# Constants of three later stages moved to buffers of their own and loaded on ScalarE's queue during the embedding

## The chip, the cores and the metric

One core of one Trainium2 chip runs the whole network as one program. The metric is the device time of that program in microseconds: the median of several runs. Beside the runs there is one profiled execution, from which the trace comes.

The engines are named by what they do: TensorE (PE: matrix products, weight loads as PEld), VectorE (DVE), ScalarE (ACT), GpSimd (POOL) and SyncE (SP), which here only issues DMAs. A "q" behind a name (SPq, POOLq) is the engine's instruction queue: DMA issues, semaphore work, barriers.

## The reference, cut to what matters

A small vision network on a batch of 128 images of 3 x 224 x 224, all in float32:

```python
h = tokens(x)                                   # 8 x 8 patches of 28 x 28, a linear map to 128, class token: 65 tokens, times pos_embed
h = h + attention0(layernorm(h))                # keys and queries rotated, softplus scores with a triangular mask
h = h + mixture(layernorm(h))                   # a router, 16 experts of 128 -> 512 -> 128, and one shared expert
h = h + attention1(layernorm(h))                # two softmaxes, one of them in a band of width 12, mixed 2/3 to 1/3
h = h + peer(layernorm(h))                      # product keys: 8 heads, top 16 of 64 by two halves, 16 experts a head
```

Between the stages the state is 128 x 65 = 8320 rows of 128 numbers. Every stage has small constants: weights, biases, masks, rotation tables and an identity matrix for TensorE's transposes.

## The kernel before

`build` (L1821) calls five functions in order: `embed`, `attend0`, `mixture`, `attend1` and `peer`. They hand the rows on through DRAM (`h0` to `h3`). Each function allocates its own SBUF buffers, its own semaphores and one block with a program for each engine, written out by hand; waits on semaphores set the order. When a function is left, its buffers are given back, `semaphores` clears its semaphores (L29) and a barrier over all engines follows (L30). So no engine begins a stage before all have ended the one before.

`embed` works on 16 blocks of 8 images. For each block SyncE loads the pixels in three parts and a rest (L111, L112) into one of two buffers: the load for block n waits until TensorE is through with block n - 2 (`acc_done`). TensorE adds up 18 chunks of 128 pixels and a rest (L143, L146); the parts hold chunks 0 and 1, 2 to 7, and 8 to 17. VectorE adds the bias and multiplies with the positions (L174), TensorE turns the tokens of the block before (`turn`, L132), ScalarE copies them to SBUF (L159) and GpSimd issues the store to `h0` (L122). ScalarE's program is `paired`: block 0, block 1, then a loop over pairs. `turn` for block n waits for `tok_ready` of block n - 1, which ScalarE's copy sets.

`attend0` begins with eleven constant loads on SyncE (L246), all counted in one semaphore, `consts_in`, which GpSimd, TensorE and VectorE await in full (176) before their first use. Behind these loads SyncE issues the row loads (L251) of its 32 steps, four images each; the first three run ahead of the loop, each held until the rows before it are normalised. TensorE first folds two weight products (L306, L307), ScalarE loads its function table (L359) and copies them out (L361, L362), VectorE scales two constants (L393, L394) and waits for both; then the first statistics of a row tile (L192, L194) start the pipeline.

`attend1` has the same form: eight constants (L500), row loads (L506), a table load on ScalarE (L588), two scalings on VectorE (L630, L631), statistics (L192).

`peer` loads eight constants (L1291), then row tiles of 128 (L1296), 65 of them. VectorE's first instruction (L1645) waits for all eight constants and is followed by a chain of preparations: means taken out of the query weights, the bias split in three parts, the keys normalised with the help of ScalarE (L1532, L1534) and TensorE (L1436). Only after these does VectorE take the statistics of the first row tile (L1684).

`mixture` loads its own constants and is not part of this.

The constants of a stage in SyncE's program, here those of the second attention:

```python
for to, name in ((wq, "wq1"), (wk, "wk1"), (wo, "wo1"), (bqk, "b_qk1"), (rows1, "rows1"), (bound, "bound"),
                 (thirds, "thirds"), (ident, "ident")):
    sp.dma_start(to[:], d[name]).then_inc(s["consts_in"], 16)
```

Of the kernel before, what the change touches and what calls it, by code (L numbers as in the profile page):

```python
# [16 lines left out]
GB = 4  # L17
# [59 lines left out]
def embed(nc, d, dst):  # L77

# [6 lines left out]
    with ExitStack() as ctx:  # L85
# [15 lines left out]
        with nc.Block() as block:  # L101
# [99 lines left out]

def attend0(nc, d, src, dst, table, probs, xfT):

# [3 lines left out]
    with ExitStack() as ctx:  # L207
        def sb(name, shape, dt=F32):
            return ctx.enter_context(nc.sbuf_tensor("a0_" + name, shape, dt))
        wkq = sb("wkq", [D, 4, D])  # L210
        bkq = sb("bkq", [D, 4])
        wvT = sb("wvT", [D, D]); wp = sb("wp", [D, D]); bv = sb("bv", [D, T]); bp = sb("bp", [T, D])
        wvp = sb("wvp", [D, D]); bvp = sb("bvp", [T, D])
        gate_w = sb("gate_w", [D, E])
        cos = sb("cos", [D, T]); sin = sb("sin", [D, T]); tri = sb("tri", [T, T])
        ident = sb("ident", [P, P])
        x = sb("x", [T, GB, D]); xr = sb("xr", [T, GB, D]); xn = sb("xn", [T, GB, D])
# [10 lines left out]
        ps_T, ps_l, ps_v, ps_sc, ps_out = ps[:, 0, 0:W], ps[0:T, 0, W:W + GB * E], ps[0:T, 5, :], ps[0:T, 6, 0:W], ps[0:T, 7, :]  # L228
        s = ctx.enter_context(semaphores(nc, "a0_", """consts_in folded unfolded scaled ready x_in xr_in var1 rstd1 normed x_T x_Tc kq v kq_rot vv_ready sc abs_step exp_step sp_ln
             wei_raw wei_ready out xb_ready h_ready var2 rstd2 xf_ready xf_T xf_Tc logits l_sub l_exp pb_ready  # L230
# [10 lines left out]
        with nc.Block() as block:  # L241
            @block.sync
            def _(sp):
                for to, name in ((wkq, "w_kq"), (bkq, "b_kq"), (wvT, "wvT"), (wp, "wp"), (bv, "bv_cols"), (bp, "bp_rows"),
                                 (gate_w, "gate_w"), (cos, "cos"), (sin, "sin"), (tri, "tri"), (ident, "ident")):
                    sp.dma_start(to[:], d[name]).then_inc(s["consts_in"], 16)  # L246

                def load(n):
# [31 lines left out]
            @block.gpsimd  # L280
            def _(pool):
                nc.gpsimd.memset(eps[:, :], EPS)
                nc.gpsimd.memset(mhalf[:, :], -0.5).then_inc(s["ready"], 1)
                pool.wait_ge(s["ready"], 1)
                pool.wait_ge(s["consts_in"], 176)
# [104 lines left out]
            def _(v):  # L390
                v.wait_ge(s["consts_in"], 176)

# [72 lines left out]

def attend1(nc, d, src, dst):


    with ExitStack() as ctx:
        def sb(name, shape, dt=F32):  # L470
            return ctx.enter_context(nc.sbuf_tensor("a1_" + name, shape, dt))
        wq = sb("wq", [D, D]); wk = sb("wk", [D, D]); wo = sb("wo", [D, D]); bqk = sb("bqk", [D, 2])
        rows1 = sb("rows1", [T, 3, D])
        bound = sb("bound", [T, T]); thirds = sb("thirds", [T, 2, GB])
        ident = sb("ident", [P, P])
        x = sb("x", [T, GB, D]); xr = sb("xr", [T, GB, D]); xn = sb("xn", [T, GB, D]); xb = sb("xb", [T, GB, D]); xb2 = sb("xb2", [T, GB, D])
# [8 lines left out]
        ps_AT, ps_out = ps[0:T, 5, 0:W], ps[0:T, 6, :]  # L485
        s = ctx.enter_context(semaphores(nc, "a1_", """consts_in ready scaled x_in xr_in var1 rstd1 normed x_T x_Tc qk qk_c u u_c sc near_step max_step m_ready e_out
             recip_step third_step full_step A A_T A_Tc out xb_ready xb_moved res_ready var2 rstd2 y_ready beta_step gamma_step
# [7 lines left out]
        with nc.Block() as block:  # L495
            @block.sync
            def _(sp):
                for to, name in ((wq, "wq1"), (wk, "wk1"), (wo, "wo1"), (bqk, "b_qk1"), (rows1, "rows1"), (bound, "bound"),
                                 (thirds, "thirds"), (ident, "ident")):
                    sp.dma_start(to[:], d[name]).then_inc(s["consts_in"], 16)  # L500

                def body(i):
# [14 lines left out]
            def _(pool):  # L517
                nc.gpsimd.memset(eps[:, :], EPS)
                nc.gpsimd.memset(mhalf[:, :], -0.5).then_inc(s["ready"], 1)
                pool.wait_ge(s["ready"], 1)  # L520
                pool.wait_ge(s["consts_in"], 128)

# [23 lines left out]
            def _(pe):  # L546
                pe.wait_ge(s["consts_in"], 128)
                pe.wait_ge(s["scaled"], 1)
# [38 lines left out]
            def _(a):  # L587
                nc.scalar.preload_act_table_set("natural_log_exp_and_others")  # L588
                a.wait_ge(s["consts_in"], 128)
                a.wait_ge(s["scaled"], 1)  # L590
# [36 lines left out]
            def _(v):  # L627
                v.wait_ge(s["consts_in"], 128)

# [558 lines left out]

def peer(nc, d, src, dst):

# [17 lines left out]
    with ExitStack() as ctx:  # L1208
        def sb(name, shape, dt=F32):
            return ctx.enter_context(nc.sbuf_tensor("pr_" + name, shape, dt))  # L1210
        wq = sb("wq", [P, H * QD]); brow = sb("brow", [1, H * QD]); brest = sb("brest", [1, H * QD])
        bias3 = sb("bias3", [65, H * QD], BF16); ones3 = sb("ones3", [65, P], BF16)
        wmean = sb("wmean", [P, H]); bmean = sb("bmean", [1, H])
        gb = sb("gb", [P, 2])
        blk = sb("blk", [P, 4])
        down = sb("down", [P, HI, P]); up = sb("up", [P, HI, P])
        kpad = sb("kpad", [PK, 4, P]); ksq = sb("ksq", [PK, 4, P]); knorm = sb("knorm", [PK, 4]); kblk = sb("kblk", [P, 4 * PK])
        ident = sb("ident", [P, P])
        x = sb("x", [P, D]); xr = sb("xr", [P, D]); stats = sb("stats", [P, 6]); mv = sb("mv", [P, 2])
# [20 lines left out]
        ps_in, ps_k = ps[:, 7, :], ps[:, 7, 0:4 * PK]  # L1240
        S = ctx.enter_context(semaphores(nc, "pr_", """consts_in k_step k_norm k_root k_ready k_T k_blk x_in xr_in x_var x_rstd x_norm x_T x_Tc
             q_mm q_sq q_rough q_rstd q_norm q_T q_Tc q_sqT sims norms n_max n_rough n_rstd s_ready s_taken sv_ready si_ready sif_ready svs_ready one_ready
# [43 lines left out]
        with nc.Block() as block:  # L1286
            @block.sync
            def _(sp):
                for to, name in ((wq, "wq_peer"), (brow, "brow_peer"), (gb, "gb_peer"), (blk, "blk_ones"),
                                 (down, "down_cols"), (up, "up_rows"), (kpad, "keys_pad"), (ident, "ident")):  # L1290
                    sp.dma_start(to[:], d[name]).then_inc(S["consts_in"], 16)  # L1291

                def load(t):
# [138 lines left out]
            def _(pe):  # L1432
                pe.wait_ge(S["consts_in"], 128)
                pe.wait_ge(S["k_ready"], 1)
# [207 lines left out]
            def _(v):  # L1642
                v.wait_ge(S["consts_in"], 128)
                k = Steps(v, S["k_step"])
# [177 lines left out]
def build(nc, d, out):  # L1822
# [4 lines left out]
    places = scratch("places", [E_, HI * LO])  # L1827
    embed(nc, d, h0)
    attend0(nc, d, h0, h1, table, probs, xfT)
    mixture(nc, d, h1, table, probs, xfT, places, h2)  # L1830
    attend1(nc, d, h2, h3)
    peer(nc, d, h3, out)

# [13 lines left out]
```

## Time and profile before

| | us |
|---|---|
| median of 3 runs | 3571.57 |
| lowest and highest run | 3570.07, 3572.4 |
| the profiled execution | 3575.14 |
| its span, first to last instruction | 3573.5 |

| engine | busy us | share of the span |
|---|---|---|
| TensorE | 2256.8 | 63% |
| VectorE | 2621.2 | 73% |
| ScalarE | 1449.2 | 41% |
| GpSimd | 1704.6 | 48% |

The stages in the trace, by their first instruction: the embedding from the start, the first attention from 304.59, the mixture from 659.89, the second attention from 1200.97, the last stage from 1643.65 to the end. A busy share is a mean over all five. A timeline row gives an instruction's start, its time, its engine, its line and what it writes and reads, and in brackets how long the engine stood idle before it and what ended that. Rows of like instructions in a run are drawn together (x3). A DMA issue's time is that of the issue, not of the transfer; the transfer's end is seen in its first reader, or in the view of the DMA issues.

### The profile page before, as it was taken

To read this page: it belongs to the slowest core of one execution; us is meant where nothing else is said; L and a number is where in the kernel's file an instruction comes from. 1 tells how busy PE (TensorE), PEld (TensorE's weight loads), DVE (VectorE), ACT (ScalarE), POOL (GpSimd) and SP (SyncE) were. 2 spreads that over 40 slices of the span, in tenths; PEclk is the share of its full clock that TensorE was granted. 3 is DMA by queue.
4 is the path that set the end of the run, shared out by engine and by line. 5 is a ranking of instruction groups with operands and counts; after the bars stand their busy time and mean duration, and the time that the engine had idled before them with its cause. 6 is when DMAs were issued, how large, how long until landed. Compare 5 with 4: busy or idle time off the path is not lost.

```text
span 3573.5 us, 86637 instructions
## 1 busy us (share of the span) xinstructions
PE 2256.8 (63%) x25233; PEld 1725.1 (48%) x25233; DVE 2621.2 (73%) x18238; ACT 1449.2 (41%) x4282; POOL 1704.6 (48%) x4040
## 2 busy tenths in 40 slices
PE   9996777588676455553566555665566565566654
PEld 3443665478565344442444444444444444444443
DVE  0004999555111498885999999999999999999997
ACT  0001212131111233342655555555555555555554
POOL 0001444233588555553555555555555555555554
PEclk9998888697788655565555555555555555555555
DMA  8771222221233111010000000000000000000000
GB/s 326 292 293 46 67 69 69 69 67 55 51 69 74 28 32 31 27 31 24 8 7 7 7 7 7 7 7 7 8 7 7 7 7 7 7 7 7 7 8 7
DMA packets 164121, 166.69 MB, mean 47 GB/s; under 512 B 42981, under 2 KB 148759, under 8 KB 159961
## 3 DMA queue, kind: packets, MB, share of 16 engines
q1 hardware_dynamic: 146745, 147.99, 12.5%
q0 software_dynamic: 17312, 17.92, 2.5%
q8 instruction: 31, 0.51, 0.1%
q14 instruction: 33, 0.27, 0.0%
HBM read 130.64 MB, written 35.18 MB: 46 GB/s over the span
## 4 chain that ended last, share of the span: by engine, by line
POOL 16%; ACT 13%; PE 12%; DVE 6%; issue 5%; POOLq 1%; DMA 0%; SPq 0%; DVEq 0%; ACTq 0%
PE pr_ps L1461 6%; ACT pr_apart L1608 5%; POOL pr_gblk L1400 3%; ACT pr_oh_lo L1611 3%; ACT pr_q L1561 3%; PE pr_ps L1492 2%; PE pr_ps L1453 2%; POOL pr_fis L1344 2%; POOL pr_wgs L1344 2%; ACT pr_qT L1567 1%; POOL pr_fis L1354 1%; POOL pr_wgs L1362 1%; ACT pr_s L1577 1%; DVE pr_si L1709 1%; DVE pr_sw L1711 1%
## 5 line engine op out<-in xcount | busy, mean ns | idle before, releaser
L1492 PE MATMUL pr_ps<-pr_w_hi,pr_oh_lo 128*32 128x8 f16 x16640 | 269.0, 205 | 253.7 <-ACT pr_oh_lo L1611 233.7
L1492 PEld LDWEIGHTS pr_ps<-pr_w_hi,pr_oh_lo 128*32 128x32 f16 x16640 | 264.5, 158 | 268.2 <-issue 248.2
L1323 POOL TENSOR_TENSOR pr_nln<-pr_nrm 128x16 f32<-128x16 f32 x65 | 13.9, 214 | 635.0 <-ACT pr_nrm L1541 635.0
L1453 PE MATMUL pr_ps<-pr_ident,pr_q 128*128 128x128 f32 x260 | 72.2, 433 | 334.6 <-ACT pr_q L1561 334.6
L1461 PE MATMUL pr_ps<-pr_kblk,pr_qT 128*128 128x256 f32 x520 | 243.1, 647 | 56.4 <-ACT pr_qT L1567 56.4
L143 PE MATMUL em_ps<-em_x,em_w 128*128 128x512 f32 x576 | 254.6, 601 | 7.3 <-DMA em_x<-in_x_main 7.3
L1461 PEld LDWEIGHTS pr_ps<-pr_kblk,pr_qT 128*128 128x128 f32 x520 | 163.0, 329 | 118.1 <-ACT pr_qT L1567 82.5
L1453 PEld LDWEIGHTS pr_ps<-pr_ident,pr_q 128*128 128x128 f32 x260 | 46.5, 217 | 358.8 <-issue 332.2
L1766 DVE TENSOR_SCALAR pr_oh_lo<-pr_lo 128x256 f16<-128x256 uint16 x1560 | 218.7, 218 | 0.0
L1608 ACT ACTIVATE pr_apart<-pr_lo,pr_minus 128x256 f16<-128x256 uint16 x520 | 213.9, 502 | 0.0
L1709 DVE FIND_INDEX8 pr_si<-pr_sv,pr_s 128x8 uint32<-128x64 f32 x1040 | 203.5, 219 | 0.0
L1721 DVE FIND_INDEX8 pr_si<-pr_sv,pr_sw 128x8 uint32<-128x64 f32 x1040 | 203.4, 219 | 0.0
L174 DVE SCALAR_TENSOR_TENSOR em_tokT<-em_ps,em_bias,em_pos 128x512 f32<-128x512 f32 x16 | 12.0, 750 | 260.3 <-PE em_ps L132 251.9
L1711 DVE MATCH_REPLACE8 pr_sw<-pr_sv,pr_s 128x64 f32<-128x64 f32 x1040 | 202.8, 209 | 0.0
L1561 ACT ACTIVATE pr_q<-pr_ps,pr_hrstd 128x64 f32<-128x64 f32 x520 | 113.8, 330 | 174.2 <-POOL pr_hrstd L1327 174.2
L143 PEld LDWEIGHTS em_ps<-em_x,em_w 128*128 128x128 f32 x576 | 109.4, 192 | 141.6 <-issue 131.8
L1552 ACT ACTIVATE pr_qs<-pr_ps 128x64 f32<-128x64 f32 x520 | 107.9, 239 | 158.9 <-PE pr_ps L1447 158.9
L122 POOL DMA_DIRECT2D h<-em_tok x16 | 12.6, 785 | 286.4 <-ACT em_tok L159 286.4
L1400 POOL TENSOR_TENSOR pr_gblk<-pr_act,pr_wE 32x128 f32<-32x128 f32 x260 | 132.9, 511 | 28.7 <-DVE pr_wE L1777 9.8
L1446 PE MATMUL pr_ps<-pr_wq,pr_xT 128*128 128x512 f32 x130 | 129.2, 1097 | 26.2 <-ACT pr_xT L1547 26.2
L860 POOL DMA_INDIRECT h<-mx_y,mx_idx x80 | 129.8, 1623 | 23.3 <-issue 22.6
L1716 DVE MAX8 pr_sv<-pr_sw 128x8 f32<-128x64 f32 x1040 | 137.7, 209 | 2.8
(321 smaller groups left out, 7365.2 us busy)
## 6 DMA issues: line engine op xcount, KB each, us to landing
em_x<-in_x_main SPq DMA_DIRECT2D x16, 2560.0 KB, 13.5
em_x<-in_x_main SPq DMA_DIRECT2D x16, 1536.0 KB, 7.0
mx_w_e<-in_w_ffn SPq DMA_DIRECT2D x16, 578.0 KB, 3.9
a_x<-h SPq DMA_DIRECT2D x64, 130.0 KB
a_xr<-h SPq DMA_DIRECT2D x64, 130.0 KB
h<-a_h SPq DMA_DIRECT2D x64, 130.0 KB
em_x<-in_x_main SPq DMA_DIRECT2D x16, 512.0 KB, 3.8
h<-em_tok POOLq DMA_DIRECT2D x16, 260.0 KB, 10.0
```

Of the source, the lines that this page charges most:

```text
L143: nc.tensor.matmul(ps[:, k, :], w[:, c, :], x[:, k, c, :], start=(c == 0), stop=False)
L1344: both = lambda to, of, n: nc.gpsimd.tensor_tensor(v_[:, :, to:to + n], v_[:, :, to:to + n], more[:, :, of - SLOTS:of - SLOTS + n], ALU.add)
L1400: last = nc.gpsimd.tensor_tensor(gblk[r, :, g * TG:(g + 1) * TG], act[r, k, :, g * TG:(g + 1) * TG], wE[r, :, :].rearrange("p t a -> p a t ...
L1453: last = nc.tensor.transpose(ps_qT[:, j * P:(j + 1) * P], q[:, j * P:(j + 1) * P], ident[:, :])
L1461: last = nc.tensor.matmul(ps_s[:, j // 2, (j % 2) * 256:(j % 2 + 1) * 256], qT[:, j, :], kblk[:, :], start=True, stop=True)
L1492: last = nc.tensor.matmul(ps_w[g * 32:(g + 1) * 32, u * HI * SPLIT:(u + 1) * HI * SPLIT], oh_lo[:, :, c], w_hi[:, :, :, c].rearrange("p a ...
L1561: last = nc.scalar.activation(q[:, h * QD:(h + 1) * QD], ps_q[:, h * QD:(h + 1) * QD], ACT.Copy, scale=hrstd[:, h:h + 1])
L1608: last = nc.scalar.activation(apart[:, e - e0, :], lo[:, :], ACT.Abs, bias=minus[:, e:e + 1])
L1709: nc.vector.max_index(si[:, r, 0:8], sv[:, r, 0:8], s[:, r, :])
L1711: last = nc.vector.match_replace(sw[:, r, :], sv[:, r, 0:8], s[:, r, :], TAKEN)
L1721: last = nc.vector.max_index(si[:, r, 8:16], sv[:, r, 8:16], sw[:, r, :])
L1766: last = nc.vector.tensor_scalar(oh_lo[:, e, :], lo[:, :], float(e), None, ALU.is_equal)
```

## The change

A table `LATER` names, for three stages, a semaphore and the constants. `build` allocates one SBUF buffer for each name (the identity once, where each stage had its own) and three semaphores, `a0_in`, `a1_in` and `pr_in`, ahead of `embed`, and keeps them until after `peer`; they are then cleared with one more barrier. ScalarE issues the 25 loads in `embed`, between its copies of block 0 and of block 1. The loops at the head of SyncE's programs in `attend0`, `attend1` and `peer` go, and the engines wait for the new semaphores in place of `consts_in`. The constants are scaled and changed in place as before. `mixture` stays as it is. The total of the loads is about 1.8 MB.

```diff
+LATER = (("a0_in", ("ident", "w_kq", "b_kq", "wvT", "wp", "bv_cols", "bp_rows", "gate_w", "cos", "sin", "tri")),
+         ("a1_in", ("wq1", "wk1", "wo1", "b_qk1", "rows1", "bound", "thirds")),
+         ("pr_in", ("wq_peer", "brow_peer", "gb_peer", "blk_ones", "down_cols", "up_rows", "keys_pad")))
...
@@ embed, ScalarE
-                paired(a, body, BLOCKS)
+                body(0, 0)
+                for ready, names in LATER:
+                    for name in names:
+                        a.dma_start(held[name][:], d[name]).then_inc(held[ready], 16)
+                body(1, 1)
+                with a.Fori(1, BLOCKS // 2) as g:
+                    for k in range(2):
+                        body(2 * g + k, k)
...
@@ attend0, SyncE
-                for to, name in ((wkq, "w_kq"), (bkq, "b_kq"), (wvT, "wvT"), (wp, "wp"), (bv, "bv_cols"), (bp, "bp_rows"),
-                                 (gate_w, "gate_w"), (cos, "cos"), (sin, "sin"), (tri, "tri"), (ident, "ident")):
-                    sp.dma_start(to[:], d[name]).then_inc(s["consts_in"], 16)
...
@@ attend0, the other engines (attend1: 128 becomes 112 of a1_in; peer: 128 becomes 112 of pr_in)
-                pe.wait_ge(s["consts_in"], 176)
+                pe.wait_ge(held["a0_in"], 176)
...
@@ build
-    embed(nc, d, h0)
...
+    with ExitStack() as ctx:
+        held = {name: ctx.enter_context(nc.sbuf_tensor("of_" + name, list(d[name].shape), F32)) for _, names in LATER for name in names}
+        held.update(ctx.enter_context(semaphores(nc, "of_", "a0_in a1_in pr_in")))
+        embed(nc, d, h0, held)
...
```

## Rows read from the trace of the kernel before

**Rows 1.** The page's part 2: busy tenths in 40 slices of the span, VectorE.

```profile
DVE  0004999555111498885999999999999999999997
```

**Rows 2.** Timeline, start of the first attention: start us, us, instruction [idle before <-releaser].

```profile
304.59 0.34 SPq L246 DMA_DIRECT2D a_wkq<-in_w_kq  x1
...
304.60 1.28 ACT L359 ACT_TABLE_LOAD   x1 [6.58 <-PEq L30]
...
309.53 7.63 SPq L251 DMA_DIRECT2D a_x<-h  x2
...
311.03 0.80 PE L306 MATMUL a_ps<-a_wp,a_wvT 128*128 128x128 f32 x2 [16.95 <-DMA a_ident<-in_ident]
...
311.62 0.63 PE L307 MATMUL a_ps<-a_wp,a_bv 128*65 128x128 f32 x2
...
312.46 0.26 ACT L362 ACTIVATE a_bvp<-a_ps 65x128 f32<-65x128 f32 x1
312.85 0.06 DVE L192 MEMSET a_gate<- 65x1 f32 x1 [1.47 <-ACT a_bvp L362]
```

**Rows 3.** Timeline, start of the second attention.

```profile
1200.97 0.34 SPq L500 DMA_DIRECT2D a_wq<-in_wq  x1
...
1204.45 22.21 SPq L506 DMA_DIRECT2D a_x<-h  x4
...
1207.02 0.06 DVE L192 MEMSET a_gate<- 65x1 f32 x1 [0.91 <-DMA a_x<-h]
```

**Rows 4.** Timeline, start of the last stage.

```profile
1643.65 0.34 SPq L1291 DMA_DIRECT2D pr_wq<-in_wq_peer  x1
...
1647.42 56.40 SPq L1296 DMA_DIRECT2D pr_x<-h  x4
1650.26 0.48 DVE L1645 MEMSET pr_gblk<- 128x512 f32 x1 [12.37 <-DMA pr_ident<-in_ident]
...
1663.98 0.29 DVE L1684 BATCH_NORM_STATS2 pr_stats<-pr_x 128x6 f32<-128x128 f32 x1
```

**Rows 5.** Timeline, embedding, from the end of block 1 to block 3.

```profile
45.52 1.36 SPq L111 DMA_DIRECT2D em_x<-in_x_main  x3
...
46.39 1.08 ACT L159 ACTIVATE em_tok<-em_ps 65x512 f32<-65x512 f32 x2 [44.24 <-PE em_ps L132]
...
63.72 15.62 PE L143 MATMUL em_ps<-em_x,em_w 128*128 128x512 f32 x36
63.91 1.08 ACT L159 ACTIVATE em_tok<-em_ps 65x512 f32<-65x512 f32 x2 [16.45 <-PE em_ps L132]
...
80.31 1.09 PE L132 MATMUL em_ps<-em_ident,em_tokT 128*65 128x128 f32 x8
```

**Rows 6.** DMA issues: queue, count, KB each, median us from issue to landing.

```profile
em_x<-in_x_main SPq DMA_DIRECT2D x16, 2560.0 KB, 13.5
```

**Rows 7.** Busy time by stretch: us, engines (instructions), PEclk, DMA share, GB/s.

```profile
46.30:63.80 17.50, 17.50 (x48) 7.85 (x47) 0.75 (x1) 1.08 (x2) 1.06 (x1) 1.00 0.73 291
304.60:311.00 6.40, 0.00 (x0) 0.00 (x0) 0.00 (x0) 1.28 (x1) 0.14 (x2) 0.50 0.42 105
1201.00:1205.80 4.80, 0.00 (x0) 0.00 (x0) 0.00 (x0) 1.27 (x1) 0.12 (x2) 0.50 0.33 88
1643.70:1650.20 6.50, 0.00 (x0) 0.00 (x0) 0.00 (x0) 1.24 (x1) 0.25 (x6) 0.50 0.60 162
```

**Rows 8.** Line 29, a stage's clearing of its semaphores: ns min/median/max, first to last start.

```profile
L29 POOLq DRAIN  x5: 90/127/162, 304.0 to 3572.6; - x5
```

**Rows 9.** Timeline, SyncE in the first block.

```profile
10.24 4.61 SPq L112 DMA_DIRECT2D em_x_rest<-in_x_rest  x1
```

**Rows 10.** Timeline, SyncE late in the first attention, the row loads.

```profile
578.87 0.34 SPq L251 DMA_DIRECT2D a_x<-h  x1
...
588.88 0.34 SPq L251 DMA_DIRECT2D a_x<-h  x1
...
599.34 0.34 SPq L251 DMA_DIRECT2D a_x<-h  x1
```

More of the change, by code:

```diff
@@ L199, in row_stats, with attend0 @@
     last.then_inc(done, 1)
-def attend0(nc, d, src, dst, table, probs, xfT):
+def attend0(nc, d, src, dst, table, probs, xfT, held):
     E = 16
@@ L228, in attend0 @@
         ps_T, ps_l, ps_v, ps_sc, ps_out = ps[:, 0, 0:W], ps[0:T, 0, W:W + GB * E], ps[0:T, 5, :], ps[0:T, 6, 0:W], ps[0:T, 7, :]
-        s = ctx.enter_context(semaphores(nc, "a0_", """consts_in folded unfolded scaled ready x_in xr_in var1 rstd1 normed x_T x_Tc kq v kq_rot vv_ready sc abs_step exp_step sp_ln
+        s = ctx.enter_context(semaphores(nc, "a0_", """folded unfolded scaled ready x_in xr_in var1 rstd1 normed x_T x_Tc kq v kq_rot vv_ready sc abs_step exp_step sp_ln
              wei_raw wei_ready out xb_ready h_ready var2 rstd2 xf_ready xf_T xf_Tc logits l_sub l_exp pb_ready
@@ L284, in _ @@
                 pool.wait_ge(s["ready"], 1)
-                pool.wait_ge(s["consts_in"], 176)
+                pool.wait_ge(held["a0_in"], 176)
                 def body(i):
@@ L390, in _ @@
             def _(v):
-                v.wait_ge(s["consts_in"], 176)
+                v.wait_ge(held["a0_in"], 176)
                 nc.vector.tensor_scalar(wkq[:, 0:2, :], wkq[:, 0:2, :], D ** -0.5, None, ALU.mult)
@@ L463, in _, with attend1 @@
                 pipelined(v, body, STEPS, 3, 1)
-def attend1(nc, d, src, dst):
+def attend1(nc, d, src, dst, held):
     with ExitStack() as ctx:
@@ L471, in sb @@
             return ctx.enter_context(nc.sbuf_tensor("a1_" + name, shape, dt))
[L472 to L475, printed above, removed]
+        wq, wk, wo, bqk, rows1, bound, thirds, ident = (held[n] for n in ("wq1", "wk1", "wo1", "b_qk1", "rows1", "bound", "thirds", "ident"))
         x = sb("x", [T, GB, D]); xr = sb("xr", [T, GB, D]); xn = sb("xn", [T, GB, D]); xb = sb("xb", [T, GB, D]); xb2 = sb("xb2", [T, GB, D])
@@ L520, in _ @@
                 pool.wait_ge(s["ready"], 1)
-                pool.wait_ge(s["consts_in"], 128)
+                pool.wait_ge(held["a1_in"], 112)
                 def body(i):
@@ L546, in _ @@
             def _(pe):
-                pe.wait_ge(s["consts_in"], 128)
+                pe.wait_ge(held["a1_in"], 112)
                 pe.wait_ge(s["scaled"], 1)
@@ L588, in _ @@
                 nc.scalar.preload_act_table_set("natural_log_exp_and_others")
-                a.wait_ge(s["consts_in"], 128)
+                a.wait_ge(held["a1_in"], 112)
                 a.wait_ge(s["scaled"], 1)
@@ L627, in _ @@
             def _(v):
-                v.wait_ge(s["consts_in"], 128)
+                v.wait_ge(held["a1_in"], 112)
                 nc.vector.tensor_scalar(wq[:, :], wq[:, :], D ** -0.5, None, ALU.mult)
@@ L1186, with peer @@
 TILES = N // P
-def peer(nc, d, src, dst):
+def peer(nc, d, src, dst, held):
     H, QD, HALF, PK, K = 8, 64, 32, 64, 16
@@ L1210, in sb @@
             return ctx.enter_context(nc.sbuf_tensor("pr_" + name, shape, dt))
[L1211 removed]
+        wq, brow, gb, blk, down, up, kpad, ident = (held[n] for n in ("wq_peer", "brow_peer", "gb_peer", "blk_ones", "down_cols", "up_rows", "keys_pad", "ident"))
+        brest = sb("brest", [1, H * QD])
         bias3 = sb("bias3", [65, H * QD], BF16); ones3 = sb("ones3", [65, P], BF16)
         wmean = sb("wmean", [P, H]); bmean = sb("bmean", [1, H])
[L1214 to L1218, printed above, removed]
+        ksq = sb("ksq", [PK, 4, P]); knorm = sb("knorm", [PK, 4]); kblk = sb("kblk", [P, 4 * PK])
         x = sb("x", [P, D]); xr = sb("xr", [P, D]); stats = sb("stats", [P, 6]); mv = sb("mv", [P, 2])
@@ L1432, in _ @@
             def _(pe):
-                pe.wait_ge(S["consts_in"], 128)
+                pe.wait_ge(held["pr_in"], 112)
                 pe.wait_ge(S["k_ready"], 1)
@@ L1642, in _ @@
             def _(v):
-                v.wait_ge(S["consts_in"], 128)
+                v.wait_ge(held["pr_in"], 112)
                 k = Steps(v, S["k_step"])
@@ L1827, in build @@
     places = scratch("places", [E_, HI * LO])
-    embed(nc, d, h0)
[L1829 to L1832, printed above, removed]
+    with ExitStack() as ctx:
+        held = {name: ctx.enter_context(nc.sbuf_tensor("of_" + name, list(d[name].shape), F32)) for _, names in LATER for name in names}
+        held.update(ctx.enter_context(semaphores(nc, "of_", "a0_in a1_in pr_in")))
+        embed(nc, d, h0, held)
+        attend0(nc, d, h0, h1, table, probs, xfT, held)
+        mixture(nc, d, h1, table, probs, xfT, places, h2)
+        attend1(nc, d, h2, h3, held)
+        peer(nc, d, h3, out, held)
 def kernel(**inputs):
```

20 lines of the change are left out of this document (5 added, 15 removed).

## The prediction

> **What bounds the kernel now.** I read the page's busy shares by slice first. The kernel is five stages one after the other, and each stage ends in a barrier, so what a stage gains is not eaten by the next. VectorE's row shows the two ends: nothing in the first slices, the embedding, where TensorE is busy for 17.50 us of 17.50 [rows 7], and 9 tenths from the middle to the end, the last stage's loop [rows 1]. Neither loop is edited by the change. What it touches lies between them: at three stage starts the page's coarse slices hide a short stretch in which only SyncE works. So next I read the timeline around each of those starts.
>
> In the first attention SyncE issues eleven constant loads from 304.59 on and only then, at 309.53, the first tile of rows. TensorE waits for the last constant until 311.03, multiplies, ScalarE copies the products out until 312.72, and VectorE's statistics begin at 312.85 [rows 2]. In the second attention eight constants go ahead: 1200.97 to 1204.45, and the statistics begin when the row tile has landed, at 1207.02 [rows 3]. In the last stage again eight: VectorE, whose first instruction waits for all of them, stands from 1643.65 to 1650.26 and then works through a serial preparation until it touches the first row tile at 1663.98 [rows 4]. Nothing else runs in these stretches, so they are on the path that sets the end.
>
> **First attention.** After the change the constants lie in SBUF and the row load is SyncE's first instruction, at 304.59. A tile of this size took 1207.02 - 1204.45 = 2.57 us from its issue to its first reader [rows 3], so it is there at 307.16. The other input of VectorE is the folded product. TensorE may start at 304.6 and took from 311.03 to 312.25, 1.2 us: 305.8. ScalarE's table load, which starts with the stage and lasts 1.28 us, ends at 305.88; its copies ended 0.47 us after the product, at 312.72, and VectorE went on 0.13 later, so it is free at about 306.48 [rows 2]. The row load is last, so the statistics start at 307.16 and not at 312.85: 5.69 us. Bounds: in the trace of before the tile was there by 312.85, at most 3.32 us after its issue, which leaves a gain of 4.94; if it lands before the fold is through, the gain is 312.85 - 306.48 = 6.37.
>
> **Second attention.** Here the row load is last already. It moves from 1204.45 to 1200.97: 3.48 us. VectorE's two scalings, behind which it stands now, run while the load is on its way. With the same spread of the landing as above the bounds are 2.7 and 4.3.
>
> **Last stage.** VectorE's preparation is the path, and it starts with the stage: 1650.26 - 1643.65 = 6.61 us. What is late next? The row tile, issued first, is there near 1643.65 + 2.57 = 1646.2, and is wanted at 1663.98 - 6.61 = 1657.4: 11 us early. GpSimd's memsets and ScalarE's table load end by 1645. So all of it counts; 6.4 to 6.7.
>
> Sum of the three: 5.69 + 3.48 + 6.61 = 15.78 us.
>
> **What is added at the end.** Three semaphores of their own are cleared after the last stage, with one more barrier behind the last one. After the embedding, clear and barrier took from 304.0 to the next stage's first issue at 304.59 [rows 2, 8]; after the last stage, with far more semaphores to clear, from 3572.6 to the span's end at 3573.5 [rows 8]. I take the nearer one, 0.6 us; bounds 0 and 0.9.
>
> **What is added to the embedding.** Twenty-five DMAs are issued by ScalarE (the two further loads of the identity are dropped). They stand between its copies of block 0 and block 1, so I ask who waits for ScalarE and who shares the DMA engines.
>
> ScalarE: it is done with block 0 at 47.47 and starts block 1 at 63.91 [rows 5]. SyncE's own pace for the same loads is 4.94 us for 11, 3.48 for 8 and 3.77 for 8 [rows 2 to 4], so 0.45, 0.44 and 0.47 each, and 25 take 11.3 us, to 58.8. If they take longer, block 1's copies slip, and the one who waits for these is TensorE with its transposes at 80.31 [rows 5]: ScalarE may begin them as late as 79.1. So there are 31.6 us for the 25, 1.26 us each. Cost 0.
>
> The DMA engines: over block 2 they are at 0.73 of 17.5 us [rows 7], 12.8 us of work. The constants cost them 0.42 x 6.4 + 0.33 x 4.8 + 0.60 x 6.5 = 8.2 us in the three stretches where they ran almost alone [rows 7]. Together that is more than the block's time, so the block's own loads come later. They have room: the largest part for block 3 is issued at about 46.5 and lands 13.5 us later [rows 5, 6], at 60.0. TensorE starts block 3 at 63.72 and needs that part after 8 of 18 chunks of a 15.62 us run [rows 5], at 70.6. So 10.6 us of slack against 8.2. The remaining backlog is worked off in the next blocks, whose loads have the same room, at 4.7 us a block. TensorE, which sets the embedding's time, does not stop. I take 0. Upper bound: if the loads were held for the whole time that the constants took where they ran alone, 6.4 + 4.8 + 6.5 = 17.7 us [rows 7], TensorE would stand for 7.1 us.
>
> The Trainium skill ("DMA: Bandwidth & Descriptors", section "Issuing engines are not separate DMA queues") says that DMAs issued from ScalarE, SyncE or GpSimd run on the same 16 engines and interleave, and that another issuer saves only issue time. By that the constants are not free beside the stream but push it back by their own 8.2 us; the slack of 10.6 still holds it, and the sum is the same. No row above shows two large issuers at once; the rule is why the first rival below is alive.
>
> **The sum.** 15.78 - 0.6 = 15.2 us. The profiled execution took 3575.14 us, its span 3573.5; with 15.2 less it is 3559.9 and 3558.3. That execution is 3.57 us above the median of the runs, 3571.57. Taken off the median: 3556.4 us. What this can't see is the phase in which the loops run. The first attention's steps are not equal: late in its loop its row loads are 10.01 and 10.46 us apart in turn [rows 10]. If all 32 steps became fast, up to 16 x 0.45 = 7 us would go; if all became slow, about as much would come. The three runs differ by only 2.3 us, so I allow a part of it in the range.
>
> **Rivals.**
> A. The constants hold up the embedding's stream. For: 12.8 + 8.2 us of work in 17.5. Against: 10.6 us of slack. Price up to 7.1 us: 3563.5.
> B. ScalarE's issues block (slower than before). SyncE once stood 4.61 us in a single issue, when the first blocks' loads were all queued [rows 9]. If ScalarE's 25 took that, they would end at 47.5 + 115 = 162.7, TensorE would stand 83.6 us at its transposes, and the kernel would take about 3640. It costs from 1.26 us an issue, and turns the sign from (31.6 + 15.2) / 25 = 1.87 us an issue. Against: SyncE issued block 3's loads without a stop at the same time [rows 5].
> C. The waits are covered anyway: rows or code arrive no earlier, and something I took for idle is still late. Then 3571. Against: the path is read instruction by instruction, and barriers keep the stages apart.
> D. The first attention falls into slow steps throughout: 7 us back, about 3563.6, or near no change with a part of A.
>
> **Numbers.** The forecast has 0.74 (its own range 3552 to 3560), A 0.08, B 0.06, C 0.04, D 0.08. A change under 0.2%, 7.1 us, can't be told from none for this kernel; the line is at 3564.4. Faster: forecast, most of A and D, 0.86. Within: C and the rest of A and D, 0.08. Slower: B, 0.06. The range takes the upper bounds of the landings and a part of the loop phase below, A's price above: 3551 to 3564.
>
> **What would show it.** Statistics of the first attention starting 2.6 us after its first row load, with SyncE's row load first in the stage; the same in the second; VectorE's large memset within 0.1 us of the last stage's start; TensorE without a gap from 28 us to the end of the embedding; ScalarE's 25 issues over before its second pair of copies; one more clear of semaphores at the end, about 0.6 us. The prediction is wrong if TensorE stops in blocks 2 to 4, if the row tiles land much later than 2.6 us when they go first, or if the loops' steps differ from before.

## The result

The kernel with the change takes 3555.78 us (median of seven runs, 3553.77 to 3559.04), the kernel before 3570.24 us (seven runs, 3565.58 to 3572.4). The ratio is 0.9958, with a 95% interval from 0.9948 to 0.9968: 14.5 us faster, between 11 and 19. The profiled execution of the change took 3559.04 us with a span of 3557.4; before it was 3575.14 and 3573.5.

The page of the change, part 2, VectorE (answers to [rows 1]; slice 19 reads 6 where it read 5, all others are as before):

```profile
DVE  0004999555111498886999999999999999999997
```

So the view in slices doesn't show the change. The timelines of the stage starts do. The first attention of the change (start us, us, instruction, [idle before <-releaser]):

```profile
305.15 0.40 SPq L255 DMA_DIRECT2D a_x<-h  x1
...
305.20 0.76 PE L310 MATMUL a_ps<-of_wp,of_wvT 128*128 128x128 f32 x2 [10.84 <-PEq L30]
...
306.63 0.26 ACT L366 ACTIVATE a_bvp<-a_ps 65x128 f32<-65x128 f32 x1
307.57 0.06 DVE L204 MEMSET a_gate<- 65x1 f32 x1 [1.99 <-DMA a_x<-h]
```

The row load is the stage's first instruction, TensorE starts 0.05 us behind it, the fold is copied out at 306.89, and the statistics wait for the row tile alone: 2.42 us after its issue. In [rows 2] the same instruction came 8.26 us after the stage's start. The second attention and the last stage, in the same view of the change:

```profile
1198.45 0.36 SPq L503 DMA_DIRECT2D a_x<-h  x1
...
1200.85 0.06 DVE L204 MEMSET a_gate<- 65x1 f32 x1 [2.06 <-DMA a_x<-h]
...
1637.28 0.35 SPq L1286 DMA_DIRECT2D pr_x<-h  x1
...
1637.45 0.48 DVE L1635 MEMSET pr_gblk<- 128x512 f32 x1 [5.97 <-PEq L30]
...
1651.19 0.29 DVE L1674 BATCH_NORM_STATS2 pr_stats<-pr_x 128x6 f32<-128x128 f32 x1
```

The second attention's statistics come 2.40 us after the start (6.05 in [rows 3]). VectorE begins the last stage 0.17 us after the stage's first issue (6.61 in [rows 4]) and is at the first row tile after 13.91 us (20.33).

The embedding of the change, from the 25 issues to block 3 (answers to [rows 5]):

```profile
45.80 1.36 SPq L116 DMA_DIRECT2D em_x<-in_x_main  x3
46.47 15.62 PE L148 MATMUL em_ps<-em_x,em_w 128*128 128x512 f32 x36
46.67 0.59 ACT L164 ACTIVATE em_tok<-em_ps 65x512 f32<-65x512 f32 x1 [44.53 <-PE em_ps L137]
46.68 0.43 ACTq L170 DMA_DIRECT2D of_ident<-in_ident  x1
...
51.46 1.28 ACTq L170 DMA_DIRECT2D of_sin<-in_sin  x1
52.77 4.99 ACTq L170 DMA_DIRECT2D of_tri<-in_tri  x1
...
63.71 0.54 ACTq L170 DMA_DIRECT2D of_keys_pad<-in_keys_pad  x1
64.00 15.62 PE L148 MATMUL em_ps<-em_x,em_w 128*128 128x512 f32 x36
...
64.36 1.07 ACT L164 ACTIVATE em_tok<-em_ps 65x512 f32<-65x512 f32 x2 [16.61 <-PE em_ps L137]
```

TensorE goes from run to run as before. But the 25 issues took 17.6 us, not 11.3, one of them stood for 4.99 us, and ScalarE's copies of block 1, which stand behind them in its program, came 1.29 us after TensorE began to turn the tokens (63.07), where it was 1.12 before (62.79 to 63.91). The issues held them for 0.17 us, and in the repetition of the change (its copies 63.42, TensorE's turn 61.64) for 0.66; nobody waited for that. The DMA engines, by block, in the change, and the middle one of these blocks in the kernel before (us, busy us and count of PE, PEld, DVE, ACT, POOL, granted clock, DMA share, GB/s; answers to [rows 7]):

```profile
46.30:63.80 17.50, 17.50 (x49) 7.85 (x47) 0.75 (x1) 1.08 (x2) 1.06 (x1) 1.00 1.01 352
63.80:81.30 17.50, 17.50 (x48) 7.85 (x47) 0.75 (x1) 1.07 (x2) 0.80 (x1) 1.00 0.85 335
81.30:98.80 17.50, 17.50 (x48) 7.85 (x47) 0.75 (x1) 1.08 (x2) 0.76 (x1) 1.00 0.72 291
```

```profile
63.80:81.30 17.50, 17.50 (x48) 7.85 (x47) 0.75 (x1) 1.08 (x2) 0.80 (x1) 1.00 0.73 291
```

The engines are full for one block (1.01 against 0.73), work off the rest in the next (0.85 against 0.73), and are near the old level in the third. The excess of the first two, 0.28 + 0.12 of 17.5 us, is 7.0 us; 8.2 were predicted.

At the end one clear of semaphores more (L29 in the change, six in place of five):

```profile
L29 POOLq DRAIN  x6: 67/115/162, 304.6 to 3556.9; - x6
```

From the last store's issue to the span's end it is 3557.4 - 3554.15 = 3.25 us; before it was 3573.5 - 3570.62 = 2.88. The additional clear and barrier cost 0.4 us.

Three profiles cut by stage (us, from the timelines; a start runs from the stage's first instruction to the first statistics of a row tile, the rest from there to the next stage; the last kernel is the change profiled once more, beside a later experiment):

| kernel | embedding | attention 0: start, rest | mixture | attention 1: start, rest | last stage: start, rest | span |
|---|---|---|---|---|---|---|
| before | 304.59 | 8.26, 347.04 | 541.08 | 6.05, 436.63 | 20.33, 1909.52 | 3573.5 |
| the change | 305.15 | 2.42, 346.11 | 544.77 | 2.40, 436.43 | 13.91, 1906.21 | 3557.4 |
| the change again | 303.66 | 2.35, 348.21 | 541.04 | 2.21, 436.28 | 13.90, 1906.55 | 3554.2 |

The three starts give 5.84 + 3.65 + 6.42 = 15.91 us of the 16.1 between the first two spans. The rest nearly cancels: embedding -0.56, first attention's loop +0.93, mixture -3.69, second attention's loop +0.20, last stage's loop with the end +3.31. The mixture and the loops weren't edited; the third row shows that the same program varies by as much.

### The profile page after: what moved, and what is told of

The parts are those of the page before. It is cut to its first block, busy times and chain, and to the rows that moved or that the text cites. A ratio compares the mean times of both kernels' runs of the same rounds, so it can differ in the third digit from the quotient of the medians.

```text
span 3557.4 us, 86648 instructions
## 1 busy us (share of the span) xinstructions
PE 2257.3 (63%) x25233; PEld 1727.5 (49%) x25233; DVE 2622.2 (74%) x18238; ACT 1448.5 (41%) x4282; POOL 1699.0 (48%) x4040
## 3 DMA queue, kind: packets, MB, share of 16 engines
q10 hardware_dynamic: 3064, 1.86, 0.2%
## 4 chain that ended last, share of the span: by engine, by line
POOL 15%; ACT 13%; PE 12%; DVE 7%; issue 5%; POOLq 1%; DVEq 0%; ACTq 0%
PE pr_ps L1451 6%; ACT pr_apart L1598 4%; POOL pr_gblk L1390 3%; ACT pr_oh_lo L1601 3%; ACT pr_q L1551 3%; PE pr_ps L1482 2%; PE pr_ps L1443 2%; POOL pr_fis L1334 2%; POOL pr_wgs L1334 2%; ACT pr_qT L1557 1%; POOL pr_fis L1344 1%; POOL pr_wgs L1352 1%; ACT pr_s L1567 1%; DVE pr_si L1699 1%; DVE pr_si L1711 1%
## 5 line engine op out<-in xcount | busy, mean ns | idle before, releaser
L1443 PE MATMUL pr_ps<-of_ident,pr_q 128*128 128x128 f32 x260 | 72.2, 433 | 334.0 <-ACT pr_q L1551 334.0
L1443 PEld LDWEIGHTS pr_ps<-of_ident,pr_q 128*128 128x128 f32 x260 | 46.5, 217 | 357.9 <-issue 331.1
L1390 POOL TENSOR_TENSOR pr_gblk<-pr_act,pr_wE 32x128 f32<-32x128 f32 x260 | 132.5, 510 | 28.7 <-DVE pr_wE L1767 9.8
L1436 PE MATMUL pr_ps<-of_wq_peer,pr_xT 128*128 128x512 f32 x130 | 129.1, 1095 | 26.3 <-ACT pr_xT L1537 26.3
```

The source lines that it names most:

```text
L1390: last = nc.gpsimd.tensor_tensor(gblk[r, :, g * TG:(g + 1) * TG], act[r, k, :, g * TG:(g + 1) * TG], wE[r, :, :].rearrange("p t a -> p a t ...
L1443: last = nc.tensor.transpose(ps_qT[:, j * P:(j + 1) * P], q[:, j * P:(j + 1) * P], ident[:, :])
```

## The experiments

The theory: each stage start loses the time that its constants took, the gain is where they are loaded and not by whom, and TensorE's stream in the embedding hides the loads as long as they stay within its slack. The rivals: the embedding pays a part, another queue alone would do, or something other than the constants was shortened.

**One stage at a time.** Three kernels hold only one group early; the other two groups go back to SyncE's queue ahead of the row loads, in the new buffers. The edit of the first one, with the second attention's loads on SyncE:

```diff
                 for ready, names in LATER:
-                    for name in names:
+                    for name in names if ready in ('a0_in',) else ():
                         a.dma_start(held[name][:], d[name]).then_inc(held[ready], 16)
...
+                for name in LATER[1][1]:
+                    sp.dma_start(held[name][:], d[name]).then_inc(held["a1_in"], 16)
```

> Only the first attention's constants are loaded in the embedding; the other two groups go back to SyncE at the head of their stages, into the same held buffers (7 loads each, the identity being there already). Theory, the gain is the three waits at the stage starts: first attention's statistics about 2.4 us after the stage's start instead of 8.3 (5.8 us), one load fewer in each of the other two (0.4 and 0.6), the last clear 0.45 back: 6 to 6.5 us faster than before. Rival, the gain comes from where the buffers lie or from loops that happened to run shorter: as fast as the full change (14.5 us faster), or no gain.

> Only the second attention's constants are loaded in the embedding. Theory: its statistics 2.4 us after the stage's start instead of 6.05 (3.65 us), 0.6 from one load fewer in the last stage, 0.45 back at the end: 3.5 to 4 us faster than before; the first attention's start unchanged at 8.3 us. Rival (buffer positions or loops): 14.5 us, or none.

> Only the last stage's constants are loaded in the embedding. Theory: VectorE's first memset at the stage's start instead of 6.6 us into it (6.4 us), 0.4 from one load fewer in the second attention, 0.45 back: 6 to 6.5 us faster than before. Rival (buffer positions or loops): 14.5 us, or none. The three single kernels should add up to the full change's 14.5 plus about 1 us of clears and 1 to 2 us of spared loads counted twice.

Measured against 3572.91 us of the kernel before in the same series: 3565.97 (0.9982, 0.9973 to 0.9991), 3567.31 (0.9983, 0.9974 to 0.9992) and 3566.01 (0.9977, 0.9968 to 0.9986), so 6.9, 5.6 and 6.9 us. The first statistics of each attention, in the kernels with the group early, and VectorE's first memset of the last stage in the third:

```profile
306.46 0.06 DVE L204 MEMSET a_gate<- 65x1 f32 x1 [1.99 <-DMA a_x<-h]
```

```profile
1199.57 0.35 SPq L506 DMA_DIRECT2D a_x<-h  x1
...
1201.81 0.06 DVE L204 MEMSET a_gate<- 65x1 f32 x1 [1.90 <-DMA a_x<-h]
```

```profile
1643.60 0.35 SPq L1292 DMA_DIRECT2D pr_x<-h  x1
1643.78 0.48 DVE L1641 MEMSET pr_gblk<- 128x512 f32 x1 [5.98 <-PEq L30]
```

By stage starts, each kernel shortens its own start as the change does (2.41, 2.24 and 13.92 us) and leaves the others near those of before. Where the second attention keeps its constants its start is still 0.55 us shorter, as the identity is not among them. The three gains add up to 19.4 us against 14.5 for the whole, but each has an interval of 3 us to both sides, so the sum and the whole can't be told apart, nor the second kernel's 5.6 from the 3.5 to 4 that were expected. Each group pays by itself, by its stage's start.

**ScalarE's queue, but at the stage.** Nothing is loaded early; each stage's constants are issued by ScalarE when the stage begins, beside SyncE's row loads.

```diff
                 nc.scalar.preload_act_table_set("natural_log_exp_and_others")
+                for name in LATER[0][1]:
+                    a.dma_start(held[name][:], d[name]).then_inc(held["a0_in"], 16)
```

> All three groups are issued on ScalarE's queue, but at the head of their own stage instead of in the embedding; SyncE's first instruction is the row load as in the change. Theory, what counts is that the constants are there early: first attention no better (the fold still waits for eleven loads, statistics at about 8 us), second attention 4.9 us instead of 6.05, last stage 6.0 instead of 6.6; with 0.45 back at the end 1 to 2.5 us faster than before. Rival, it is enough that the row loads don't stand behind the constants on SyncE's queue: 12 to 15 us faster.

3573.47 us against 3572.91: 1.0001 (0.9992 to 1.001), so between 2.9 us faster and 3.6 slower. The first attention in its timeline:

```profile
303.96 0.40 SPq L255 DMA_DIRECT2D a_x<-h  x1
...
304.00 0.39 ACTq L365 DMA_DIRECT2D of_ident<-in_ident  x1
...
308.88 0.43 ACTq L365 DMA_DIRECT2D of_tri<-in_tri  x1
...
310.70 0.79 PE L310 MATMUL a_ps<-of_wp,of_wvT 128*128 128x128 f32 x2 [16.92 <-DMA of_tri<-in_tri]
...
312.51 0.06 DVE L204 MEMSET a_gate<- 65x1 f32 x1 [1.46 <-issue]
```

The row load goes first here too, and yet the statistics start 8.5 us after the stage's start, as before: now the constants are last, at 0.45 us an issue on ScalarE as on SyncE. In the second attention the statistics start after 4.87 us (6.05 before), in the last stage VectorE's memset after 6.28 (6.61), both near what was expected; the 1.2 us that the three starts give together lie within the interval. So the change's gain is the time of the loads, not the second queue: that another queue would do alone falls, and with it that the place of the buffers did it, for this kernel uses the same ones. The Trainium skill ("DMA: Bandwidth & Descriptors", section "Issuing engines are not separate DMA queues") says that a second issuer saves only issue time. The trace agrees: where the row tile was last, in the second attention, 1.18 us went, and in the first, where the last of eleven issues ends the wait, nothing.

**How much slack the embedding had.** Behind the 25 loads ScalarE issues three more, of 2560 KB each, into buffers that nothing reads.

```diff
+                for i in range(3):
+                    a.dma_start(more[i][:], d["x_main"][i, :, 8:18]).then_inc(s["more_in"], 16)
                 body(1, 1)
```

> The full change, and behind the 25 loads ScalarE issues three more of 2.56 MB each into unused buffers (6.6 us of the DMA engines each at the rate of the first blocks). Theory, the constants cost nothing because the embedding's own loads have about 10 us of slack: 8.2 + 19.8 us of foreign work overdraw it, and TensorE stands in the embedding for about 12 us (5 to 18), around the starts of blocks 3 to 5; everything after it is only shifted. Rival, the two queues don't take from each other: TensorE's waits stay at the 8 us of the first blocks and the time is that of the change.

A single run: 3563.68 us, with an embedding of 309.75 us. TensorE's waits in the embedding from 20 us on (waited for: us in total, times, longest):

```profile
PE em_ps L149 <- DMA em_x<-in_x_main: 4.5, 2, 2.6
```

This row is absent in the change and in the kernel before. The two waits lie at 103.04 (2.60 us) and 110.31 (1.86 us) in its timeline, some 40 us behind these issues. So the stream can be held up, in the way of rival A, but it took 7680 KB on top, four times the change's 1.86 MB, to do so, and then it cost about 5 us and not the 12 that were expected. The slack itself held: 13.5 + 10.6 = 24.1 us from issue to landing are free for a block's largest part, and by the view of the DMA issues the one issued behind 62 us landed after 23.6 us and nobody waited, the next after 29.6. What the 12 left out is the room in the later blocks, which the prediction names with 4.7 us each: the DMA share is 0.97 to 1.03 in each of the five stretches of 17.5 us from 45 to 132.5 us, and 0.72 behind them.

**Why one issue stood for 5 us.** First the groups in reverse order (keys and weights of the last stage first), then reversed and spread, one group behind each of the blocks 0, 1 and 2.

```diff
-                for ready, names in LATER:
+                for ready, names in LATER[::-1]:
                     for name in names:
```

> The full change with the three groups issued in reverse: last stage's, second attention's, first attention's. In the change one issue of the 25, the eleventh (a mask of 65 x 65), took 5.0 us and the one before it 1.3, the others 0.3 to 0.8. Theory, the queue holds a limited number of waiting transfers while the pixel stream has the engines: an issue of several us comes again at about the eleventh place, now at another load. Rival, it is that load's own form: the long issue stays with the mask. The time is that of the change either way, 3555 to 3559.

```diff
+                for n, (ready, names) in enumerate(LATER[::-1]):
                     for name in names:
                         a.dma_start(held[name][:], d[name]).then_inc(held[ready], 16)
+                    body(n + 1, (n + 1) % 2)
```

> The full change with the last stage's loads issued behind block 0, the second attention's behind block 1, the first attention's behind block 2. In both orders tried the issue of 1.3 us came after 1089 rows (one row for each partition that a load fills; 9 loads in one, 10 in the other), the long one behind it. Theory, the queue takes about that many waiting rows: 705 and 642 rows go out at 0.3 to 0.8 us an issue, and only the third group with its 1282 rows has a long issue, at its last or next to last load. Rival, the pixel stream's state decides and not the rows waiting: long issues in the first group as well. Time as the change.

Single runs of 3554.37 and 3559.74 us; seven runs of the change lie 5.3 us apart, so these show no difference. The long issues, in the reversed kernel and in the spread one:

```profile
50.54 1.30 ACTq L170 DMA_DIRECT2D of_b_qk<-in_b_qk  x1
51.87 4.75 ACTq L170 DMA_DIRECT2D of_rows<-in_rows  x1
...
62.32 0.43 ACTq L170 DMA_DIRECT2D of_tri<-in_tri  x1
```

```profile
82.74 0.35 ACTq L170 DMA_DIRECT2D of_ident<-in_ident  x1
...
87.41 0.81 ACTq L170 DMA_DIRECT2D of_sin<-in_sin  x1
88.25 5.70 ACTq L170 DMA_DIRECT2D of_tri<-in_tri  x1
```

The mask's load (tri) is not the cause: where it goes last in the reversed kernel, it takes 0.43 us. What the long ones share is what is queued ahead. Counting one row for each partition that a load fills, 1089 rows stand before sin in the change, and 1089 before b_qk in the reversed kernel; the issue that follows each, behind 1217 rows, is the one that stands. By bytes they differ (555 KB against 1093 KB ahead of the shorter of the two); by loads they hardly do (10 and 11 ahead of the long one), so a limit by loads is not excluded. In the spread kernel the groups of 705 and 707 rows (the text before that run has 642 for the second) go through without a long issue, and only the third, of 1282 rows, has one, again at tri; it is the twenty-fifth issue there. The kernels with one group early agree: the group of 1282 rows alone has a single long issue (5.69 us, at tri), the other two have none. And where the same eleven loads were issued at the stage's start, with no stream beside them, none was over 0.66 us. So beside the stream an issue stands once some 1200 rows have gone to the same queue within about 6 us. That is not the whole rule: behind the long issue 1412 more rows go out in 6.1 to 6.5 us in both orders, and none stands. In all nine traces that have a long issue it ends 11.1 to 11.4 us after the queue's first issue (46.68 to 57.76 in the change, 82.74 to 93.95 in the spread kernel), which would fit rows that land and make room. But SyncE's pixel loads of the block were issued 0.9 us before that first issue in each of them, so it would fit as well that the stream of the block comes to its end; no run separates the two. A pixel stream isn't needed in any case: at the start of the mixture the second issue on SyncE's queue stands for 4.7 to 5.7 us in every kernel profiled, behind a single load of 8320 rows of 16 numbers (probs), so of 64 bytes each.

**The mixture's constants too.** The change leaves the third stage out. Here its seven constants and the shared expert's weights are held as well, and issued behind block 1; the mixture then loads only what depends on the stage before.

```diff
                 body(1, 1)
+                for name in MIXED:
+                    a.dma_start(held[name][:], d[name]).then_inc(held["mx_in"], 16)
+                a.dma_start(held["w_s"][:, :], d["w_ffn"][E_]).then_inc(held["mx_in"], 16)
```

> The full change, and the mixture's own constants and shared weights (about 1 MB, eight loads) are issued by ScalarE behind block 1 of the embedding. In the mixture TensorE starts at 670.55, 10.7 us after the stage's start, on the last of nine loads, while VectorE has the input ready at 669.1; the shared expert's first product follows at 674.4. Theory: TensorE starts 1.5 us earlier and the shared expert 2 us: 2 us faster than the change, 16 to 17 faster than before. Rival: the shared expert's rows, which arrive as late as before, take the place of the constants: no more than the change, 14 to 15 faster.

3557.2 us, 0.9958 (0.9944 to 0.9971), where the change had 0.9958 in its own series: the 2 us that were expected are too few to be told from none by the times. The start of the mixture in its timeline, and in that of the change:

```profile
654.56 0.32 SPq L793 DMA_DIRECT2D mx_raw<-probs  x1
654.93 5.67 SPq L798 DMA_DIRECT2D mx_xT<-xfT  x1
662.94 2.27 DVE L1046 COPY mx_rawp<-mx_raw 104x80 f32<-104x80 f32 x16 [7.14 <-DMA mx_raw<-probs]
...
665.36 1.62 PE L913 MATMUL mx_ps<-of_ident,mx_rawp 104*128 104x104 f32 x8 [15.46 <-DVE mx_rawp L1046]
```

```profile
653.68 0.33 SPq L790 DMA_DIRECT2D mx_raw<-probs  x1
654.06 4.74 SPq L793 DMA_DIRECT2D mx_ident<-in_ident  x1
...
660.53 2.29 DVE L1047 COPY mx_rawp<-mx_raw 104x80 f32<-104x80 f32 x16 [5.60 <-DMA mx_raw<-probs]
...
664.25 2.15 PE L914 MATMUL mx_ps<-mx_ident,mx_rawp 104*128 104x104 f32 x9 [15.23 <-DMA mx_row_no<-in_row_no]
```

TensorE starts 10.8 us after the stage's start where it was 10.6 with the constants. They are out of the way, but the table of probabilities, issued first in both, lands later: VectorE's copies start 8.4 us after its issue instead of 6.9. The xT load now follows it directly, but that is not shown to be the reason: in the two kernels of the next experiment, whose mixture is that of the change, the copies start 8.2 us after the issue too, and 6.9 to 7.0 in the ten others. What these three share and the ten lack is further buffers held from the embedding on; whether that matters was not tried. In this execution the new wait takes the place of the old one.

**What is left in the last stage's start.** Of its 13.9 us most is VectorE's preparation of weights that are now there since the embedding. Two kernels do it in the embedding, in VectorE's idle time: behind block 1, and behind block 2. The second ran beside a repetition of the change. What is moved: the means out of the weights, the bias in three parts, the scaling of up_rows and the squares of the keys. The edit of the second kernel; the first has neither of the two calls of body that are added:

```diff
                 body(0, 0)
                 body(1, 1)
+                body(2, 0)
+                v.wait_ge(held["pr_in"], 112)
...
+                body(3, 1)
```

> The full change, and VectorE's preparation of the query weights, bias, value rows and key norms for the last stage runs in the embedding, behind block 1, where VectorE is busy 0.75 us of 17.5. In the change the last stage's first statistics begin 13.9 us after its start. Theory, that chain is the path there: ScalarE's root behind its table load, key scaling, transposes and one copy remain, about 4 us, and the rows are there at 2.4: 9.5 to 10 us faster than the change, 24 to 25 faster than before. Rival, VectorE is late in the embedding and TensorE stands there: the gain is given back.

> As the kernel that prepares early, but VectorE's preparation stands behind its work for block 2 instead of block 1. There the constants landed only at 71.5 us, the preparation ended at 81.8 instead of before 80, TensorE stood 3.1 us at its transposes and the embedding ended about 4.9 us late, half of what the last stage's start had gained (13.9 to 3.8 us). Theory: behind block 2 the constants have long landed, 10.3 us of work fit into VectorE's idle 16.7 us, the embedding ends at 304 as before and the last stage keeps its 10 us: 9 to 11 us faster than the change, 24 to 26 faster than before. Rival, the 4.9 us have another cause (VectorE's work beside TensorE): the embedding ends at 309 again.

> The change itself, for comparison on the same chip: 14 to 16 us faster than before.

Behind block 1: 3556.27 us, 0.995 (0.9936 to 0.9963), 18 us faster than before where 24 to 25 were expected. Its last stage starts after 3.83 us instead of 13.91, as worked out. The embedding pays, in its timeline:

```profile
71.48 0.69 DVE L200 TENSOR_REDUCE em_wmean<-of_wq_peer 128x8 f32<-128x512 f32 x1 [25.04 <-DMA of_keys_pad<-in_keys_pad]
...
81.93 0.75 DVE L189 SCALAR_TENSOR_TENSOR em_tokT<-em_ps,em_bias,em_pos 128x512 f32<-128x512 f32 x1
82.73 1.59 PE L140 MATMUL em_ps<-em_ident,em_tokT 128*65 128x128 f32 x8 [3.14 <-DVE em_tokT L189]
84.12 16.84 PE L151 MATMUL em_ps<-em_x,em_w 128*128 128x512 f32 x36
```

The last constant isn't there until 71.48. VectorE stands for it with block 2's tokens behind the wait, and TensorE stands 3.14 us for those. Its transposes and its next run are then slower as well, 1.59 and 16.84 us for 1.09 and 15.62. The granted clock of that stretch is 0.91, with 1.00 (2.4 GHz) ahead of it and behind it; in shorter stretches it is 0.67 from 82.7 to 84.1, 0.50 (the lower level, 1.2 GHz) to 85.5, 0.64 to 87.0 and 1.00 from there:

```profile
80.00:98.00 18.00, 15.27 (x38) 7.53 (x39) 3.23 (x6) 1.08 (x2) 0.77 (x1) 0.91 0.71 282
98.00:116.00 18.00, 18.00 (x48) 8.06 (x47) 0.75 (x1) 1.08 (x2) 0.77 (x1) 1.00 0.70 281
```

So a stall of 3.14 us cost 3.14 + 0.50 + 1.22 = 4.9 us; the embedding took 309.17. In the kernel with three more loads TensorE's waits of 2.60 and 1.86 us left the clock at 1.00. Behind block 2 the wait has nothing urgent behind it (timeline of the second kernel):

```profile
71.78 0.69 DVE L201 TENSOR_REDUCE em_wmean<-of_wq_peer 128x8 f32<-128x512 f32 x1 [7.53 <-DMA of_keys_pad<-in_keys_pad]
...
82.03 0.75 DVE L189 SCALAR_TENSOR_TENSOR em_tokT<-em_ps,em_bias,em_pos 128x512 f32<-128x512 f32 x1
...
97.36 1.09 PE L140 MATMUL em_ps<-em_ident,em_tokT 128*65 128x128 f32 x8
```

Block 3's tokens are ready at 82.8, and TensorE wants them at 97.36 and doesn't wait. The embedding takes 304.58 us and the whole 3549.01 us: 0.9933 (0.9919 to 0.9946), against 0.9959 (0.9945 to 0.9973, 3557.48 us) for the change in the same series. Its slowest run, 3551.19, is below the fastest of the change, 3555.87. This version beats both kernels, the one before by 22.7 us and the change by 8.5, somewhat less than the 24 to 26 and 9 to 11 that were expected; the mixture's later table (8.2 us against 7.0) would be 1.2 us of that, an estimate from its traces.

## Why the prediction held, and the steps that missed

Step by step, against the predicted 3556.4 us (3555.78 measured). That the totals meet within 0.6 us is partly luck: the kernel before came out at 3570.24 over seven runs and not at the 3571.57 that the sum starts from, and the gain of 14.5 us (15.2 predicted) is known to 4 us only. What bears the sum out is its terms:

- **First attention**, 5.69 us: 5.84. The tile came 2.42 us after its issue (2.57 taken) and was last, behind the fold; the kernel with this group alone had 2.41.
- **Second attention**, 3.48 us: 3.65, with the same landing, 2.40 us after the issue.
- **Last stage**, 6.61 us: 6.42, and nothing in place of the wait; the row tile was 11 us early by the prediction and no one waited for it.
- **The end**, 0.6 us: 0.4.
- **ScalarE's issue time** missed: 11.3 us from SyncE's pace, 17.6 measured. The pace itself held (0.45 us for most), but it had been read at stage starts where little else moved. Beside the embedding's stream the 1282 rows of the first group ran into a limit, and one issue of 1.28 and one of 4.99 us came on top. That is rival B's mechanism, in one issue of 25. So the statement that the issues would be over before the second pair of copies failed by a little: the last ended at 64.25, the copies could have begun at 64.19 (63.07 + 1.12) and began at 64.36. The cost stayed 0 because of the 31.6 us of room, which the mean of 0.70 us an issue does not fill; rival B's point was 1.26.
- **The DMA engines**, 8.2 us against 10.6 of slack: 7.0 us of work, and no wait of TensorE for it, so rival A did not occur. But the stream was not pushed back by the 8.2 us that the prediction sets against the slack: by the view of the DMA issues the two largest parts issued beside the constants landed after 13.9 and 15.2 us (14.7 and 15.5 in the repetition), where 13.5 is the median before. At most 2 us of the 10.6 were used, and with 7680 KB of loads on top the cost was 5 us. The Trainium skill ("DMA: Bandwidth & Descriptors", section "Issuing engines are not separate DMA queues") has the issuers' transfers interleave on the same engines. The windows agree: the DMA share rises to 1.01 and the excess is worked off in the next block. It was the constants that came late, as the kernel that waits in the embedding shows: the last one at 71.48, 8.8 us after its own issue and some 26 after the first.
- **The loops' phase**: no sign of rival D. The first attention's rest was 346.11 and 348.21 us in two executions of the change and 347.04 before, and 346.1 to 349.3 over all profiles. What was allowed for the first attention alone exists elsewhere: over all profiles the mixture takes 538.1 to 544.8 us and the last stage's rest 1905.8 to 1910.7, in loops that the change doesn't edit. It makes the difference of any two spans uncertain by some us, and so 16.1 us between two spans and 14.5 us between the medians don't contradict each other.

Rival C falls with the stage starts, each of which shortened by the wait that was removed. What is open: whether the limit on the queue counts rows, loads or packets, and how it is given back; what makes the mixture's table late in three kernels; and where in the mixture the 6 us of variation arise.

## What to carry to other kernels

Where barriers separate stages, the loads of a later stage's constants are a plain loss at its start, and can be paid in a stage whose bound engine has slack in its stream: look for the block period, the landing time and the first use, as here, and the gain is the wait to the first instruction that is late next. Another queue at the same moment gains little (1.0001 here, 1.2 us by the stage starts), and where another wait ends as late, as in the mixture of the kernel tried, an early load gains nothing either. Work put into an idle engine's program should stand behind what others need soon: the same preparation cost 4.9 us behind block 1 and nothing behind block 2.

## What was not expected of the hardware

- An issue stood for 4.50 to 5.70 us behind 1217 rows of one queue beside a saturated stream, in both orders of the loads; without the stream the same eleven loads took 0.36 to 0.66 us each. Behind one load of 8320 pieces of 64 bytes an issue stood as long (4.7 to 5.7 us) without a pixel stream.
- Beside 1.86 MB of small loads on ScalarE's queue, the 2560 KB loads on SyncE's landed 0.4 to 2.0 us later than the 13.5 of before; the last small load landed 8.8 us after its issue.
- ScalarE's first issue began at 46.68, 0.01 us after the start of its copy that ran until 47.26: its DMA issues run on beside its own copies.
- A stall of 3.14 us on TensorE was followed by a fall of the granted clock to its lower level (0.50 from 84.1 to 85.5 us, 1.00 again from 87.0), which added 1.7 us; waits of 2.60 and 1.86 us in another kernel were not.
- The mixture's table of probabilities, the first load of its stage, was there 6.9 to 7.0 us after its issue in ten kernels and 8.2 to 8.4 in three, two of which have the same loads behind it as the ten.
